# Projections in two 64-row halves of the matmul array, in two sweeps with score tiles between them

## What was changed

Projections inside the steps (all but those of the last 13 steps, `late`) no longer contract 128 rows at once. Each is split in two outputs of 256 columns, one in each of two neighbouring banks, and in two sweeps: in the first, output 0 takes rows 0 to 63 and output 1 rows 64 to 127; in the second they change places. Between the sweeps stand score tiles. Every fill now takes two turns of the ring, and stands between the first two and the last two transposed tiles; in a step with a projection the values come last, and in a step with another fill they come ahead of the fill. ScalarE and VectorE read the banks in the new order.

```diff
         for i in range(STEPS):
-            ring += [4 * i + n for n in range(4)]
-            if i in at and at[i] not in self.late:
-                ring.append(at[i])
+            ring += [4 * i, 4 * i + 1]
+            if self.shares_ring(i):
+                ring += [at[i], at[i]]
+            ring += [4 * i + 2, 4 * i + 3]
...
     def in_a_row(self, i):
-        return i - 1 not in self.at or self.at[i - 1] in self.late
+        return not self.shares_ring(i) and not self.shares_ring(i - 1)
...
+            def project_by_halves(dst, moving, swap):
+                for n, (weights, features) in enumerate(moving):
+                    for t in range(2):
+                        g = slice(TILE * (t ^ swap), TILE * (t ^ swap) + TILE)
+                        one = mm(dst[:, t, :], weights(t)[g], features(t)[g], start=(swap, n) == (0, 0),
+                                 stop=(swap, n) == (1, len(moving) - 1))
+                return one
+
+            def feature_products(et, operands):
+                rows_of = slice(et * P, (et + 1) * P)
+                for hi, lo, u in operands:
+                    for dt in range(DT):
+                        for w, f in ((w_hi, hi), (w_hi, lo), (w_lo, hi)):
+                            yield (lambda t, w=w, u=u, dt=dt: w[:, u, dt, rows_of],
+                                   lambda t, f=f, dt=dt: f[:, dt, t * D:(t + 1) * D])
...
+            def project(ph, name, k, swap):
+                dst = bank(ph, name, k)
+                if swap == 0:
+                    take_turn(ph, (name, k))
...
+                if swap == 1:
+                    pe.wait_ge(first_sweep, sweeps[ph.b, name, k])
+                project_by_halves(dst, list(products), swap).then_inc(full if swap else first_sweep, 1)
...
                 for i in range(STEPS):
+                    has_values = prior or i >= LAG
                     for n in range(4 if ph.in_a_row(i) else 2):
                         exponents(ph, i, n)
+                    if ph.shares_ring(i) and ph.by_halves(*ph.at[i]):
+                        project(ph, *ph.at[i], swap=0)
+                        for n in (0, 1):
+                            max_scores(ph, i, n)
+                        exponents(ph, i, 2)
+                        max_scores(ph, i, 2)
+                        project(ph, *ph.at[i], swap=1)
+                        exponents(ph, i, 3)
+                        max_scores(ph, i, 3)
+                        if has_values:
+                            weigh_values(ph, i)
+                        continue
                     if maxima_run(ph, i):
                         for n in (0, 1):
                             max_scores(ph, i, n)
-                    if prior or i >= LAG:
+                    if has_values:
                         weigh_values(ph, i)
+                    if ph.shares_ring(i):
+                        fill(ph, *ph.at[i])
                     if not ph.in_a_row(i):
                         for n in (2, 3):
                             exponents(ph, i, n)
                     if maxima_run(ph, i):
                         for n in (2, 3):
                             max_scores(ph, i, n)
-                    if i in ph.at:
+                    if i in ph.at and not ph.shares_ring(i):
                         fill(ph, *ph.at[i])
...
                 # ScalarE
+                    if ph.shares_ring(i):
+                        between = 3 if ph.by_halves(*ph.at[i]) else 2
+                        exponentials(ph, i, range(2, between))
+                        evacuate(ph, *ph.at[i])
+                        exponentials(ph, i, range(between, 4))
+                        continue
...
                 # VectorE
+                    ahead = 4
+                    if ph.shares_ring(i):
+                        ahead = 3 if ph.by_halves(*ph.at[i]) else 2
                     if maxima_run(ph, i):
-                        for n in range(4):
+                        for n in range(ahead):
                             maximum(ph, i, n)
                     if i in ph.at:
                         evacuate(ph, *ph.at[i])
+                    if maxima_run(ph, i):
+                        for n in range(ahead, 4):
+                            maximum(ph, i, n)
```

More of the change, by code:

```diff
@@ L92 @@
 FEATURES = ("oT", "hT", "h2T")
+PROJECTIONS = ("qk", "v", "wo", "gate", "pre")
 BY_ACT = ("maxT", "oT", "hT", "h2T", "qk", "gate", "mod_rows")
@@ L114, in __init__ @@
         self.places = [self.place(n) for n in range(len(self.plan))] if self.by_turns else []
-        late = [(name, k) for i, name, k in self.plan if i is not None and not maxima_run(self, i)]
-        self.late = late
+        self.late = [(name, k) for i, name, k in self.plan if i is not None and not maxima_run(self, i)]
+        self.at = {step: (name, k) for step, name, k in self.plan}
         self.ring = self.turn_of_banks()
         self.features = [(name, k) for _, name, k in self.plan if name in FEATURES]
-        self.at = {step: (name, k) for step, name, k in self.plan}
     def of_steps(self):
@@ L153, in turn_of_banks, with shares_ring, by_halves, second_turn @@
             return []
-        at = {i: (name, k) for i, name, k in self.plan}
+        at = self.at
         ring = []
         for i in range(STEPS):
-            ring += [4 * i + n for n in range(4)]
-            if i in at and at[i] not in self.late:
-                ring.append(at[i])
+            ring += [4 * i, 4 * i + 1]
+            if self.shares_ring(i):
+                ring += [at[i], at[i]]
+            ring += [4 * i + 2, 4 * i + 3]
         assert all(isinstance(user, int) for user in ring[-TURNS:])
         return ring
+    def shares_ring(self, i):
+        return i in self.at and self.at[i] not in self.late
+    def by_halves(self, name, k):
+        return not self.by_turns and name in PROJECTIONS and (name, k) not in self.late
     def in_a_row(self, i):
-        return i - 1 not in self.at or self.at[i - 1] in self.late
+        return not self.shares_ring(i) and not self.shares_ring(i - 1)
     def turn(self, user):
         n = self.ring.index(user)
+        return (n - len(self.ring)) % TURNS, self.ring[n - TURNS] if n >= TURNS else None
+    def second_turn(self, user):
+        n = self.ring.index(user) + 1
         return (n - len(self.ring)) % TURNS, self.ring[n - TURNS] if n >= TURNS else None
@@ L314, in adaln_layer @@
         halves = nc.dram_tensor("halves", (BATCH, 2, PIECES, D, L), F32, kind="Internal").ap()
-        scoresT = [pb(f"scoresT{i}", [P, HALF]) for i in range(TURNS)]
+        scoresT_pair = [pb(f"scoresT{i}", [P, 2, HALF]) for i in range(TURNS // 2)]
+        scoresT = [scoresT_pair[i // 2][:, i % 2, :] for i in range(TURNS)]
         scores = [pb(f"scores{i}", [P, HALF]) for i in range(BANKS)]
@@ L347, in adaln_layer @@
         pv_done = sem("pv_done")
+        first_sweep = sem("first_sweep")
         acc_used = sem("acc_used")
@@ L396, in adaln_layer @@
         before, first, mid, last, after = phases()
+        halved = [(ph.b, name, k) for ph in (first, *map(mid, range(1, BATCH - 1)), last)
+                  for _, name, k in ph.plan if ph.by_halves(name, k)]
+        sweeps = {projection: n + 1 for n, projection in enumerate(halved)}
         def q_of(slot, h):
@@ L416, in bank, with two_halves @@
                 return scores[ph.late.index((name, k)) % BANKS]
+            if ph.by_halves(name, k):
+                return scoresT_pair[ph.turn((name, k))[0] // 2][:, :, 0:D]
             return scoresT[ph.turn((name, k))[0]]
+        def two_halves(ap):
+            return ap if len(ap.shape) == 3 else by_token(ap)
         def qk_before(ph, name):
@@ L451, in take_turn @@
                 place, prior = ph.turn(user)
+                if not isinstance(user, int):
+                    place, prior = ph.second_turn(user)
                 if prior is None:
@@ L457, in take_turn @@
                     wait_read(ph, *prior)
-                return scoresT[place]
+                return scoresT[ph.turn(user)[0]]
             def exponents(ph, i, n):
@@ new lines, in token_products @@
+            def token_products(u, k):
+                for dt in range(DT):
+                    for f, w in ((f_hi, w_hi), (f_hi, w_lo), (f_lo, w_hi)):
+                        yield (lambda t, f=f, dt=dt: f[:, dt, (2 * k + t) * P:(2 * k + t + 1) * P],
+                               lambda t, w=w, dt=dt: w[:, u, dt, :])
+            def project(ph, name, k, swap):
+                dst = bank(ph, name, k)
+                if swap == 0:
+                    take_turn(ph, (name, k))
+                if name == "qk":
+                    th = k % 2
+                    if swap == 0:
+                        pe.wait_ge(split_features, ph.split("hT", 2 * th + 1))
+                    half = slice(th * HALF, (th + 1) * HALF)
+                    products = feature_products(k // 4, [(f_hi[:, :, half], f_lo[:, :, half], WQ + k // 2 % 2)])
+                elif name == "gate":
```

(36 more changed lines are left out.)

## The program it belongs to

```python
h = _layernorm(x) * (1 + ca) + sa
Q, K, V = proj(Wq, bq), proj(Wk, bk), proj(Wv, bv)
scores = einsum('bhqd,bhkd->bhqk', Q, K) / sqrt(dk)
out = einsum('bhqk,bhkd->bhqd', softmax(scores) * col_scale, V)
x = x + ga * (out @ Wo.T + bo)
h = _layernorm(x) * (1 + cb) + sb
# ffn, one step per batch: ft, it = sigmoid(x@w.T + c@u.T + b); gt = tanh(...); c = ft*c + it*gt
x = x + gb * tanh(h @ wo.T + c_final @ uo.T + bo)
```

## Baseline

| what | value |
|---|---|
| time, median of 3 (lowest to highest) | 1058.58 us (1057.39 to 1060.41) |
| the profiled execution: time, span | 1056.78 us, 1054.9 us |
| TensorE matmuls busy | 1002.5 us, 95% of the span |
| VectorE, ScalarE, GpSimd busy | 828.0 us (78%), 654.4 us (62%), 297.1 us (28%) |
| chain that ended last, by engine | PE 86%, DVE 10%, issue 1%, ACT 1%, DMA 1% |
| granted TensorE clock, mean | 0.978 |
| 100 to 900 us: PE, DVE, ACT busy, added up | 789.4, 673.7, 560.9 us of 800 |

### Profiler output for the unedited kernel

How to read it: one execution, slowest core, us unless ns; L and a number is a source line. 1 busy time by engine, 2 the same in 40 slices (tenths; PEclk the granted TensorE clock), 3 DMA queues, 4 the chain that set the end, 5 groups by cost and what they waited for, 6 DMA issues and landing times.

```text
span 1054.9 us, 16565 instructions
## 1 busy us (share of the span) xinstructions
PE 1002.5 (95%) x5840; PEld 501.8 (48%) x5840; DVE 828.0 (78%) x1524; ACT 654.4 (62%) x1231; POOL 297.1 (28%) x414
## 2 busy tenths in 40 slices
PE   5899999999999999999999999999999999999893
PEld 4654344433344444454354454555444335554782
DVE  6588977898899888787898887676788996621578
ACT  3106777677777767767777767555676776556142
POOL 4114443255243432000444413020341112101600
PEclk9967999999999999999999999999999999999997
DMA  6824124121412331121512421021212110001604
GB/s 248 192 79 85 36 70 132 35 77 45 122 32 68 92 116 32 46 69 44 117 31 72 147 76 58 7 71 36 77 32 72 32 32 2 11 32 56 233 1 160
DMA packets 58147, 78.56 MB, mean 74 GB/s; under 512 B 20817, under 2 KB 39121, under 8 KB 57041
## 3 DMA queue, kind: packets, MB, share of 16 engines
q1 hardware_dynamic: 57872, 77.11, 25.1%
q10 hardware_dynamic: 192, 0.39, 0.2%
HBM read 44.97 MB, written 27.26 MB: 68 GB/s over the span
## 4 chain that ended last, share of the span: by engine, by line
PE 86%; DVE 10%; issue 1%; ACT 1%; DMA 1%; SPq 0%; DVEq 0%; ACTq 0%
PE acc L488 23%; PE scoresT L469 18%; PE scores L446 16%; DVE max_half L824 6%; PE scoresT L503 5%; PE scoresT L505 4%; PE scoresT L504 4%; PE scoresT L513 2%; PE scoresT L522 2%; PE scoresT L515 2%; PE scoresT L514 2%; PE scoresT L549 2%; PE scores L503 1%; PE scores L505 1%; PE scores L504 1%
## 5 line engine op out<-in xcount | busy, mean ns | idle before, releaser
L824 DVE TENSOR_REDUCE max_half<-scores 128x1 f32<-128x512 f32 x1024 | 645.5, 684 | 137.9 <-PE scores L446 136.7
L705 ACT ACTIVATE probs<-scoresT 128x512 f32<-128x512 f32 x1024 | 546.0, 600 | 190.1 <-PE scoresT L469 188.8
L446 PE MATMUL scores<-stack 48*128 48x512 f32 x1024 | 287.9, 440 | 15.0 <-DVE max_half L824 12.2
L488 PE MATMUL acc<-probs,v_now 128*32 128x512 f32 x2048 | 273.4, 606 | 0.0
L469 PE MATMUL scoresT<-stack 51*128 51x512 f32 x1024 | 264.4, 479 | 2.3 <-ACT probs L705 1.9
L469 PEld LDWEIGHTS scoresT<-stack 51*128 51x128 f32 x1024 | 107.3, 186 | 219.9 <-ACT probs L705 184.7
L446 PEld LDWEIGHTS scores<-stack 48*128 48x128 f32 x1024 | 138.7, 189 | 122.0 <-DVE max_half L824 109.0
L1287 POOL TENSOR_SCALAR max_parts<-neg_max 128x16 bf16<-128x16 f32 x31 | 6.4, 206 | 283.6 <-DVE neg_max L833 279.2
L488 PEld LDWEIGHTS acc<-probs,v_now 128*32 128x32 f32 x2048 | 40.7, 108 | 78.7 <-issue 47.0
L503 PE MATMUL scoresT<-f_hi,w_hi 128*128 128x512 f32 x134 | 59.6, 445 | 5.1 <-DVE f_lo L892 5.1
L505 PE MATMUL scoresT<-f_hi,w_lo 128*128 128x512 f32 x134 | 53.5, 399 | 0.0
(11 more groups left out here) (220 smaller groups left out, 972.8 us busy)
## 6 DMA issues: line engine op xcount, KB each, us to landing
stack<-halves SPq DMA_DIRECT2D x378, 64.0 KB, 2.8
halves<-parts SPq DMA_DIRECT2D x32, 512.0 KB, 2.9
x<-in_x SPq DMA_DIRECT2D x4, 1024.0 KB, 7.7
xn<-in_x SPq DMA_DIRECT2D x3, 1024.0 KB, 5.9
x_spill<-x SPq DMA_DIRECT2D x3, 1024.0 KB, 4.4
pre_spill<-attn SPq DMA_DIRECT2D x12, 256.0 KB, 2.0
stack<-pre_spill SPq DMA_DIRECT2D x3, 1024.0 KB, 7.4
probs<-x_spill SPq DMA_DIRECT2D x12, 256.0 KB, 10.2
```

The costliest lines, as they stand in the source:

```text
L446: mm(scores[m % BANKS][:, :], q_of(slot, h)[0:STACK, kt * P:(kt + 1) * P], k_of(slot, h)[0:STACK, kh * HALF:(kh + 1) * HALF], start=True, ...
L488: one = mm(acc[j:j + 32, :], v_now[:, kt, head * VW:head * VW + 32], probs[:, step % (LAG + 1), h, qh * HALF:(qh + 1) * HALF], start=(kt = ...
L705: run(probs[:, step % (LAG + 1), h, qh * HALF:(qh + 1) * HALF], scoresT[ph.turn(m)[0]], ACT.Exp).then_inc(exp_done, 1)
L824: v.tensor_reduce(max_half[:, hp % 2, col:col + 1], scores[m % BANKS][:, :], AX.X, ALU.max).then_inc(scores_used, 1)
```

## Expected

The prediction took TensorE to set the pace where the change acts. It summed 31 us from projection steps plus 10 from transpose and normaliser steps minus 13 for second turns to 28 us saved: 1031 us, range 1006 to 1066.

## Measured

New time over old: 1.0452, so slower.

| | before | changed |
|---|---|---|
| time, median of 6 (lowest to highest) | 1059.49 us (1056.69 to 1066.12) | 1108.7 us (1103.22 to 1117.12) |
| ratio to before, 95% interval | | 1.0452 (1.0411 to 1.0494) |
| profiled execution: time, span | 1056.78 us, 1054.9 us | 1117.12 us, 1115.3 us |
| granted TensorE clock, mean | 0.978 | 0.958 |

The changed kernel is slower by 4.5%, 49 us. Its profiled execution is the longest of its six; their clocks go from 0.958 (1117.12 us) to 0.972 (1103.22 us). From the page after: the engines' totals, and the chain that ended last.

What follows compares the result with a forecast made beforehand.

Steps and rivals of the forecast that it cites:

- Halves side by side, 0.72 us a sweep: In split projections, two 256-column matmuls run concurrently in the two halves; a sweep of six pairs takes 0.72 us.
- The strongest way to the other side: Projection halves cannot be fed or loaded in 0.12 us: about 1150 us, half the loss 1095; slower overall given 0.24.
- 0.35 us less per projection step, 31 us on 88: Projection steps keep two of four row-mode changes, taking about 3.55 us instead of 3.90; 31 us over 88 projections.
- The price of a change between whole and half rows: On TensorE, each switch between whole-row and half-row matmuls was estimated to cost 0.2 us.
- Steps with transposes or normalisers gain 0.1 us on 95, 10 us: Such steps lose mode changes as neighbouring score tiles meet; near VectorE's pace, so 0.1 us on some 95, 10 us.
- The two turns take back 0.4 us on the 34 projections that VectorE reads, 13 us: VectorE reads these banks behind three maxima, so the next step's first tiles wait: 0.4 us each, 13 us lost.

## Review

### Why the prediction was wrong

A gain of 28 us was forecast (1031 us), 49 us were lost.

**The main cause.** The change made TensorE's next score tiles wait for the readers of its banks, and the halves won nothing against that. Put in one after the other, the parts of the change account for the whole loss:

- Every fill takes two turns of a ring of four banks. With this alone, in the old order and with whole projections, the kernel took 1083.9 us, 2.2% more than before.
- Projections by halves, in two sweeps between score tiles, with the values last and ScalarE's copy of the weighed values behind them: 1083.6 us, no change.
- The other fills between the score tiles as well: 1087.1 us.
- ScalarE's copy where the change left it. It waits for the values, which now end a projection step, and stands ahead of the exponential and the projection's reading that free the banks: 1108.7 us, 1.9% more.

The second turn and the copy make up 4.0 of the 4.5%. Of the copy's 21.6 us, 15.7 are there at an equal granted clock (1104.99 and 1089.31 us at 0.971); the rest goes with a lower clock in the runs of the changed kernel. The shares hold for this order of putting the parts in: with whole projections the new places of all fills took the kernel from 1083.9 to 1146.6 us.

**Halves side by side, 0.72 us a sweep: right.** Pairs start every 0.12 us, and a sweep took 0.71 us. The strongest way to the other side, halves that cannot be fed, did not come about, though its 1095 us for half of the loss lies near the time measured.

**0.35 us less per projection step, 31 us on 88: right only where projections follow each other and ScalarE reads them.** There a qk or gate step went from 3.91 to 3.64 us, 0.27 less (14 steps). But the sum took all 88 steps for such steps. Of those that ScalarE reads, 46 stand in steps without its copy of the values; they gained 5.7 us in all, and ahead of a fill of another kind the gain was gone. In the profiled executions the 88 steps together took 405.1 us for 390.7, and with the copy moved 388.0. The price of a change between whole and half rows, estimated at 0.2 us, comes to about 0.13 us by the 0.27 us, if all of that is put down to two changes less.

**Steps with transposes or normalisers gain 0.1 us on 95, 10 us: wrong in sign.** This is the step that failed most. Transposes went from 3.25 to 3.66 us and normalisers from 3.08 to 3.61, 31 us lost on 66 steps (some of it under a low clock); the 30 steps that turn maxima stayed at 2.72 us for 2.73. The prediction saw that such steps lose changes of array mode, and did not follow their bank round the ring. Before, the next step's first tiles took other banks than the transposes and started ahead of ScalarE's reading of them:

```profile
416.15 0.66 PE L522 MATMUL scoresT<-ident,xn 128*128 128x128 f32 x4
416.73 0.50 PE L469 MATMUL scoresT<-stack 51*128 51x512 f32 x2
417.05 0.78 ACT L738 ACTIVATE whole<-scoresT,modT 128x512 f32<-128x512 f32 x1
```

In the changed kernel a transpose's banks are read by ScalarE in 0.78 us; the next step's first two tiles take these very banks and start 0.9 us behind the end of the transposes:

```profile
446.52 0.66 PE L604 MATMUL scoresT<-ident,xn 128*128 128x128 f32 x4
447.11 0.50 PE L496 MATMUL scoresT<-stack 51*128 51x512 f32 x2
447.27 0.78 ACT L835 ACTIVATE whole<-scoresT,modT 128x512 f32<-128x512 f32 x1 [0.81 <-PE acc L515]
...
447.88 2.48 DVE L927 TENSOR_REDUCE max_half<-scores 128x1 f32<-128x512 f32 x4 [1.05 <-PE scores L471]
...
448.10 0.50 PE L496 MATMUL scoresT<-stack 51*128 51x512 f32 x2 [0.25 <-ACT whole L835]
...
448.62 0.18 PEld L471 LDWEIGHTS scores<-stack 48*128 48x128 f32 x1 [0.23 <-DVE max_half L927]
```

In this timeline of one such step the two last waits are TensorE's for ScalarE and for VectorE, which itself had stood still for 1.05 us while values and transposes ran. Putting these fills back to the end of their step alone took the kernel from 1108.7 to 1102.9 us only: they fell to 3.37 and 3.31 us, but the steps that turn maxima rose from 2.72 to 3.08 and projections ahead of another fill that ScalarE reads from 4.84 to 5.35.

**The two turns take back 0.4 us on the 34 projections that VectorE reads, 13 us: the mechanism was right, its reach was not.** They took 4.36 us on average ahead of another projection, and 4.73 ahead of another fill, where ScalarE's took 3.64, and letting VectorE read one maximum earlier, with the copy moved, took the kernel from 1.0266 to 1.0182 of before, 0.4 us for each of these steps. But the same wait hits every fill, whoever reads it, and the forecast charged it to no other. (0.4 us on 34 is 13.6 us, which the sum took as 13.)

**The copy behind the values was not in the sum at all.** The prediction took the order of values as TensorE's affair, and did not ask who on another engine waits for them in program order. Five steps went from 3.9 to 5.5 us and three longer ones from 5.3 to 6.8; in one of them ScalarE stood idle for 2.08 us ahead of its copy.

**What stays open.** The runs of the changed kernel had a lower granted clock (0.958 to 0.972) than 14 runs of the kernel before that were made beside the experiments (0.963 to 0.978); why is not shown. At nearly the same clock, 0.972 and 0.973, the changed kernel took 1103.22 us and the kernel before 1060.26 to 1062.32, so some 42 of the 49 us are there without it. In the profiled execution four steps of the first batch account for 6.6 us (18.2 us for 11.5) at a clock that had fallen ahead of the first step, in work that the change leaves as it was. The other fills' new place counts for half a per cent between the medians, within what the intervals can tell, and for 10.7 us between the two executions with a granted clock of 0.958 (1106.47 and 1117.12 us).

### What to carry to other kernels

When a change makes a piece of work hold two buffers of a short ring, write down for each user of the ring who frees its buffer, and when, before counting what the faster instructions save; here a second turn for each fill, split or not, cost 2.2%, and the halves that it was taken for won nothing. When work moves to the end of a step, look on every other engine for the in-order instruction that waits for it, and for what stands behind that instruction.

### What the runs showed of the hardware

Within a sweep the weight loads of both 64-row halves hid behind matmuls in the same halves: four instructions, two loads and two matmuls of 256 columns, fitted in each 0.12 us, the pace of a single 128-row matmul of 256 columns before. A change between array modes (whole rows, two halves of the rows, the narrow outputs of the values) cost, as an estimate, 0.13 us: a step with four of them took 3.91 us, with two 3.64. The two steps also differ in their order, and no run separates that.

The Trainium skill, "TensorEngine Tiling (Array Packing)", section "Gotcha 1: PSUM Pressure", says that row tiles write to different PSUM banks. That is why a projection by halves holds two banks; no run here put both halves in one.
